# Layer 1's first scores ahead of FFN 0's last two down products, idle products in the prologue, and FFN 0's weights in six loads

## What was changed

Three edits. (1) The last two down products and `finish_0` move from the end of PE's FFN 0 into the first three steps of layer 1's first period, behind that step's two scores; ACT's copy of the sum moves behind the second exponential, DVE's addition into step 3, and the maximum of the last early score moves from behind unit 67 to behind unit 66. FFN 0's buffers are laid out anew, so that the probabilities of the first three heads (`first_heads`) lie on none of them. The two query projections of those steps use bank 7 instead of bank 6. (2) Idle products, 512 columns of a broadcast identity whose result nobody reads, are put on PE in the prologue and in the period with b = -1. (3) The two loads of FFN 0's weights become six, one at the end of each of the periods 0 to 5.

```diff
+LOADED = 6
+FFN_0, FFN_1 = 48, 240
         ffn0 = ExitStack()
+        sbuf("first_heads", [P, 3, KC, SQ], FP32, ffn0)
+        silu0 = sbuf("silu0", [P, 2, BLK], FP32, ffn0)
         w_there = sbuf("w_there", [P, 2 * GROUP, BLK], FP32, ffn0)
-        silu0 = sbuf("silu0", [P, 2, BLK], FP32, ffn0)
...
 # tensor_program
+            def idle_products(m, times):
+                pe.wait_ge(ident_cast, 1)
+                bank_free(m)
+                for _ in range(times):
+                    nc.tensor.matmul(bank[m], ident16[:, :], ident16[:, :].unsqueeze(1).to_broadcast([P, 4, P]), start=True, stop=True)
...
 # period, behind score(n + 1, step)
+                    if n == B and step < LAG:
+                        down_0(NB * UNITS - LAG + step)
+                    if n == B and step == 2:
+                        finish_0(NB - 1, M)
+                    if b < 0:
+                        idle_products(2 * TPAIR + (step >= K_FIRST[0]), 2 if step >= K_FIRST[0] else 3)
...
-                            q_project(n + 2, m, (step,))
+                            q_project(n + 2, M if n == B else m, (step,))
...
 # ffn_0
-                for m in range(NB * UNITS - LAG, NB * UNITS):
-                    down_0(m)
-                finish_0(NB - 1, M)
...
             v_project(1, 5)
+            idle_products(2 * TPAIR, 3)
             x_turn(1, 0)
+            idle_products(2 * TPAIR, 2)
             q_project(1, 1)
+            idle_products(2 * TPAIR, 11)
             for b in range(-1, B):
...
 # scalar_program, period
+                    if n == B and step == 1:
+                        act.wait_ge(u_mul, NB * UNITS)
                     if b >= 0:
                         exponential(n, step)
+                    if n == B and step == 1:
+                        copy_sum_0(NB - 1)
...
 # vector_program, period, ahead of maximum(n + 1, step); then ffn_0
+                    if n == B and step == 3:
+                        add_sum_0(NB - 1, M)
-                    if 37 <= m and m % 2:
+                    if 37 <= m < NB * UNITS - 1 and m % 2:
                         maximum(B, (m - 37) // 2)
-                add_sum_0(NB - 1, M)
+                    if m == NB * UNITS - 2:
+                        maximum(B, STEPS - 1)
...
 # pool_program
-                pool.wait_ge(ld_ffn, FFN_0)
+                pool.wait_ge(ld_ffn, FFN_0 + 16 * (u // LOADED))
...
 # sync_program
-                nc.sync.dma_start(e_nat[:, :, :, :], A["L0_gu"]).then_inc(ld_ffn, 16)
+                load_experts(0)
+            def load_experts(part):
+                u = slice(LOADED * part, min(LOADED * (part + 1), EP + 1))
+                sp.wait_ge(ld_ffn, FFN_0 + 16 * (part - 1))
+                nc.sync.dma_start(e_nat[:, u, :, :], A["L0_gu"][:, u, :, :]).then_inc(ld_ffn, 16)
+            def load_down_0(part):
+                u = slice(LOADED * part, min(LOADED * (part + 1), EP + 1))
+                nc.sync.dma_start(down0[:, u, :], A["L0_down"][:, u, :]).then_inc(ld_down, 16)
...
-                if n == 1:
-                    nc.sync.dma_start(down0[:, :, :], A["L0_down"]).then_inc(ld_down, 16)
+                if n in (1, 2):
+                    load_experts(n)
+                if n in (3, 4, 5):
+                    load_down_0(n - 3)
```

More of the change, by code:

```diff
@@ L77 @@
              5: (1, range(0, 1)), 6: (1, range(1, 2)), 7: (1, range(2, 3)), 8: (1, range(3, 4))}
-FFN_0, FFN_1 = 48, 208
+LOADED = 6
+FFN_0, FFN_1 = 48, 240
 SHARED_EARLY = 5
@@ L620, in ffn_0 @@
                 pe.wait_ge(w_low, EP + 1)
-                pe.wait_ge(ld_down, 16)
+                pe.wait_ge(ld_down, 48)
                 for m in range(NB * UNITS):
@@ L701, in shared_down @@
                 fn = FC[c][1]
-                pe.wait_ge(ld_down, 112)
+                pe.wait_ge(ld_down, 144)
                 pe.wait_ge(su_mul, n + 1)
@@ L931, in period @@
                         if step == 1:
-                            copy_q(n + 2, m)
+                            copy_q(n + 2, M if n == B else m)
                         if step in (6, 8):
@@ L1045, in ffn_0 @@
                     nc.scalar.activation(silu0[:, m % 2, :], bank[m % 2], ACT.Silu).then_inc(silu_done, 1)
-                copy_sum_0(NB - 1)
             def split_gu(u):
```

## The computation

```python
x = x + _L0_xattn_ref(_layernorm(x), ctx, ctx, mask, ...)   # softmax(q k / sqrt(8) + mask) v, then wo
x = x + _L0_ffn_ref(_layernorm(x), ...)                     # 32 experts, the best 8 of a token weighted, one shared
x = x + _L1_xattn_ref(_layernorm(x), ctx, ctx, ...)         # the same attention with rotary q and k
x = x + _L1_ffn_ref(_layernorm(x), ...)                     # 8 experts, the best one, one shared
```

## Where the time went without the edit

| | |
|---|---|
| time, median of 3 runs | 704.29 us (703.99 to 708.37) |
| time of the profiled execution | 704.54 us |
| its span | 703.2 us |
| mean granted clock of TensorE | 0.972 |
| busy: PE, DVE, ACT, POOL | 650.3, 520.5, 400.3, 412.0 us |
| PE's share of the chain that ended last | 73% |

### Its profile

How to read it: one execution, slowest core, us unless ns; L and a number is a source line. 1 busy time by engine, 2 the same in 40 slices (tenths; PEclk the granted TensorE clock), 3 DMA queues, 4 the chain that set the end, 5 groups by cost and what they waited for, 6 DMA issues and landing times.

```text
span 703.2 us, 14101 instructions
## 1 busy us (share of the span) xinstructions
PE 650.3 (92%) x5245; PEld 343.3 (49%) x5245; DVE 520.5 (74%) x933; ACT 400.3 (57%) x567; POOL 412.0 (59%) x613
## 2 busy tenths in 40 slices
PE   4599999999999999999999979999999999898997
PEld 3133343434343667666665633334334343365996
DVE  4788999999888793833554557899998988666453
ACT  2057777778768624322222256787787777644442
POOL 3544658667412256769845582877977744647444
PEclk9659999999999999999999988999999999999999
DMA  5828633641500785675943205555655645104401
GB/s 167 220 84 256 169 125 80 154 123 38 136 2 3 132 188 130 152 162 160 214 126 81 67 24 136 148 147 154 164 150 122 147 109 173 41 24 133 120 31 38
DMA packets 66024, 84.95 MB, mean 121 GB/s; under 512 B 7712, under 2 KB 48560, under 8 KB 64192
## 3 DMA queue, kind: packets, MB, share of 16 engines
q1 hardware_dynamic: 63280, 79.44, 45.3%
q0 software_dynamic: 1760, 3.62, 1.6%
q10 hardware_dynamic: 916, 1.00, 0.6%
HBM read 57.57 MB, written 25.80 MB: 119 GB/s over the span
## 4 chain that ended last, share of the span: by engine, by line
PE 73%; ACT 12%; DVE 6%; POOL 3%; issue 3%; DMA 2%; SPq 1%; ACTq 0%; DVEq 0%; POOLq 0%
PE pair L487 12%; ACT prob L902 10%; PE misc L500 7%; PE outs L607 7%; PE outs L500 7%; PE pair L455 6%; PE pair L355 6%; PE pair L357 5%; PE pair L356 5%; PE misc L408 3%; DVE negmax L1184 2%; PE outs L393 2%; PE outs L439 1%; POOL hid L1844 1%; PE misc L511 1%
## 5 line engine op out<-in xcount | busy, mean ns | idle before, releaser
L1184 DVE TENSOR_REDUCE negmax<-pair 128x2 f32<-128x1024 f32 x256 | 306.2, 1211 | 41.1 <-PE pair L455 36.5
L902 ACT ACTIVATE prob<-pair 128x1024 f32<-128x1024 f32 x256 | 260.0, 1024 | 95.4 <-PE pair L487 90.8
L487 PE MATMUL pair<-qstack,kstack 54*128 54x256 bf16 x1024 | 102.6, 279 | 20.8 <-ACT prob L902 19.3
L455 PE MATMUL pair<-kstack,qstack 51*128 51x512 bf16 (+1 forms) x512 | 103.4, 400 | 8.1 <-DVE negmax L1184 5.2
L1415 DVE TENSOR_TENSOR hid<-pair,silu 128x512 f32<-128x512 f32 x68 | 46.6, 687 | 71.5 <-PE pair L357 53.1
L487 PEld LDWEIGHTS pair<-qstack,kstack 54*128 54x128 bf16 x1024 | 30.2, 95 | 127.9 <-ACT prob L902 102.0
L1045 ACT ACTIVATE silu<-pair 128x512 f32<-128x512 f32 x68 | 40.5, 598 | 87.8 <-PE pair L357 85.8
L500 PE MATMUL outs<-prob,vaug 128*32 128x256 f32 x1024 | 86.2, 402 | 0.0
L500 PE MATMUL misc<-prob,vaug 128*32 128x256 f32 x1024 | 81.0, 391 | 1.6 <-DVE x L1212 1.3
L607 PE MATMUL outs<-hid,down 128*128 128x512 f32 x136 | 69.8, 595 | 1.7 <-POOL hid L1844 1.5
L355 PE MATMUL pair<-xT,eh 128*128 128x512 f32 x136 | 70.3, 517 | 0.0
(11 more groups left out here) (286 smaller groups left out, 1072.5 us busy)
## 6 DMA issues: line engine op xcount, KB each, us to landing
kstack<-k_terms SPq DMA_DIRECT2D x30, 384.0 KB
w_here<-w_rows SPq DMA_DIRECT2D x32, 256.0 KB, 5.2
w_there<-w_rows SPq DMA_DIRECT2D x32, 256.0 KB, 5.2
k_terms<-kparts SPq DMA_DIRECT2D x16, 384.0 KB, 2.6
qstack<-q_terms SPq DMA_DIRECT2D x30, 192.0 KB, 4.9
ctx_nat<-in_ctxT SPq DMA_DIRECT2D x16, 256.0 KB, 3.4
k_terms<-kparts SPq DMA_DIRECT2D x16, 256.0 KB, 2.9
w_nat<-in_L_gu SPq DMA_DIRECT2D x9, 352.0 KB, 3.8
```

The source lines that it names most:

```text
L455: return nc.tensor.matmul(to, qstack[n % 3][rows, g, qt * P:(qt + 1) * P], kstack[n % 3][rows, g, :], start=True, stop=True)
L487: e = nc.tensor.matmul(bank[m + r][:, k * SQ:(k + 1) * SQ], kstack[n % 3][rows, g, (c + k) * P:(c + k + 1) * P], qstack[n % 3][rows, g, :] ...
L902: nc.scalar.activation(prob[:, quad % 2, 2 * g:2 * g + 2, c:c + 2, :].rearrange("p j c q -> p j (c q)"), pair[t_pair(n, step)][:, :, :], A ...
L1184: nc.vector.tensor_reduce(negmax[:, n % 2, 2 * g:2 * g + 2, qt], pair[score_pair(n, step)][:, :, :], AX.X, ALU.max, negate=True).then_inc( ...
```

## Forecast, written ahead of the run

PE, busy nearly all the time, was taken as the bound, its clock at half in two stretches. Gains of 2.6 + 3.0 + 4.0 = 9.6 us off the profiled 704.54 gave 694.9, about 694.8 as median; range 692.5 to 700.

## Measured

New time over old: 0.9929, so faster.

The changed kernel takes 699.2 us (median of 20 runs, 697.03 to 704.18), the kernel before 703.85 (20 runs, 701.89 to 709.79). The ratio is 0.9929, with an interval of 0.9910 to 0.9949: 0.7% faster. The forecast was 694.8 and the range 692.5 to 700.

What follows compares the result with a forecast made beforehand.

Steps and rivals of the forecast that it cites:

- Scores ahead of the down products: End of FFN 0: the new order on PE brings layer 1's fourth exponential 3.0 us earlier, bounds 2.4 to 3.3.
- The clock behind FFN 0: Layer 1's first period, steps 3 to 8: the clock no longer falls to half, 4.05 us gained, 0 as other end.
- the first rival: Behind FFN 0 the clock falls all the same and 4.0 us stay lost: 698.9 us, chance 0.18.
- Idle products: Prologue and period 0: they hold the clock at 1.00, 2.6 us gained, 0.5 of it at the first exponential.
- The second rival: The clock falls in period 0 instead, for about 10 us, losing 4.0 against the 2.6: 698.9 us, chance 0.15.
- Six loads: FFN 0's weight loads, periods 0 to 5: none on the path, cost 0, at most 0.3 us either way.
- no change of the pace in the periods 1 to 7: A sign that would show the forecast right: periods 1 to 7 run at the same pace as before.
- the queries' way through SP: POOL's results pass through SP to later queries; a shorter period tightens this, up to 1 us of waiting allowed.

Runs made afterwards that it cites:

- loads_only: The kernel before with only the six loads of FFN 0's weights added; 705.94 us, ratio 1.0012.
- idle_only: The kernel before with only the idle products in the prologue and the period b = -1 added; 704.14 us, ratio 0.9993.
- before_q_first: The kernel before, SP's queue reordered in layer 1: queries written before the key stack's load, query stack loaded before the maxima; 707.56 us, ratio 1.0037.
- all_mended: q_first_down with nine idle products in period 0's first four steps and none in the last two steps ahead of period 0; 698.61 us, ratio 0.9894.
- scores_idle: The changed kernel without the six loads; 699.52 us, ratio 0.9929 to the kernel before.
- before_hold: The kernel before with seven idle products in steps 1 to 3 of layer 1's first period; 703.52 us, ratio 0.9979.
- q_first: The changed kernel, SP's queue reordered in layer 1: queries written before the key stack's load, query stack loaded before the maxima; 698.77 us, ratio 0.9923.
- q_first_down: q_first with the load of layer 1's down weights moved from period 13 to period 15; 699.66 us, ratio 0.9881.

## Afterwards

### Why the prediction was right, and which terms were off

The direction and the two terms behind FFN 0 came as forecast in the profiled execution, but the time did not. The bounds of the sum were 693 to 696.5; both the profiled 697.62 and the median of 699.2 lie outside them. They lie inside the range only because it took in two rivals at 698.9, and neither of these came in the profiled execution; that the range holds is in part luck. (The sum gives 694.7 rather than 694.8; nothing hangs on it.)

**Scores ahead of the down products: right.** Forecast 3.0 us, measured 3.05. The steps came as laid out: the table load starts 0.02 us behind the SiLU, the second, third and fourth exponentials start 1.85, 3.91 and 5.43 us after the first (forecast 1.7, 4.05, 5.5), down product 67 has no wait, the transposes wait for a copy on ACT (0.38), and the addition on DVE delays no score.

**The clock behind FFN 0: the mechanism right, the size that of one execution.** Forecast 4.05, measured 4.02, and all nine profiles with the new order have 7.68 or 7.69 us from step 3 to step 8, while the clock fell in all five with the old one. So the first rival, that it falls all the same, is refuted as far as nine executions go. The rule on transposes by which it was to come (the Trainium skill, "TensorE: Matmul & The Clock Gate", Part 4: PE-mode transpose) is not decided by it: the four transposes stand between products, with gaps of 0.38 and 0.20 us about them, and there is no stretch of transposes alone. What the profile of before could not tell is that its fall was a long one. From SiLU to step 8 it takes 22.09 us; `loads_only`, `idle_only` and `before_q_first`, with the same order there, take 19.82, 19.86 and 19.28. Against those the new order's 15.02 is worth 4.3 to 4.8 us, not 7.1. In size that would account for the 2.3 us between the difference of the two profiles, 6.92, and that of the medians, 4.65. The runs point elsewhere for the larger part: the profile of before is 0.7 us above the median of its kernel, that of the changed kernel 1.6 below its own, the second fastest of 20. Fourteen of these 20 runs have a lower mean granted clock than the profiled one (0.992 to 0.998), with a median of 700.4 us; the other six have 698.1. The profiles of the variants show where the clock can fall in such runs (period 0, period 14, FFN 1); where it did in these isn't recorded.

**Idle products: 2.2 instead of 2.6, where they hold.** Period 0's six steps took 9.09 (forecast 9.2). Of the 0.5 us at the first exponential 0.06 is left: the last two idle products (38.87, 0.60) stand between the last score and the first transposed ones. `all_mended`, without them, starts 0.3 us earlier than the changed kernel, but the profiles differ by as much among themselves (39.85 to 40.48 with them), and its second exponential, 2.73 us behind the last score ahead of period 0 (38.88), comes hardly earlier than the 2.81 of the changed kernel: DVE's maxima set the pace there, and the prediction had its gain from PE's lengths. The second rival came in a part of the executions: of seven profiles with edit 2 and nothing in period 0, three kept 1.00 and four fell there, at 43.5 to 44.9 us, and lost 0.8 to 2.1 us in the six steps, not the 4.0 of the prediction. Why some fall isn't settled.

**Six loads: right**, nothing. But the sign "no change of the pace in the periods 1 to 7" did not come: all nine profiles with idle products lost 0.5 to 1.5 us there. That the 2.2 us of period 0 are still there at the last SiLU is luck, 0.7 lost and 0.7 back in FFN 0.

**The term that was mis-sized: the queries' way through SP.** The prediction said "a period that is shorter by several us makes that tighter, and I allow up to 1 us of waiting for it", and put 0 into the sum. From step 8 to the first exponential of period 15 it was 2.2 us, and 2.1, 1.8 and 2.2 in `scores_idle`, `idle_only` and `before_hold`, which keep SP's order too. `q_first` and `q_first_down` show the cause: with the queries' writes ahead of the keys' stack and their stack ahead of the maxima, and nothing else changed in layer 1 up to period 12, these waits are gone. With 2.6 lost in place of 0 (2.2 here and 0.4 in the last period) and 2.2 gained in place of 2.6 the sum is 6.65 us, and the profiled execution has 6.92.

Why a margin of some tenths held in `loads_only` and not in `idle_only`, which go through layer 1's first period at the same pace (9.22 and 9.26), stays open. From the issue of the queries' writes to that of the stack it is 6.57 us in the rows of before and 7.01 in those of after: this distance varies by as much as the margin. So the cause of the waits is shown to be SP's order, and what tips them in one execution is not.

### What to carry to other kernels

Before you book a gain, look for what arrives just in time: a load with 4.1 us to land that needs 3.9 shows as no wait at all, and takes back a part of what the stage ahead of it saves. A clock term read from one profile is one draw; read the same distance in several executions before it goes into a sum in full. Removing the chain of single operations held the clock behind FFN 0 in nine profiles of nine; idle products ahead of period 0 held it there in three of seven.

### What the runs showed of the hardware that was not expected

The cost of a short wait on TensorE can be several times its length: 1.59 us of waiting in `q_first` were followed by 10.2 us at a granted clock of 0.50 (1.2 GHz), which lost 3.6 us more, and 1.75 us in `all_mended` by 3.4 us, which lost 1.7 more. The 2.94 us in the prologue before were followed by half clock too. Not each such wait has that sequel: the 1.26 us behind a DVE addition in layer 1's last period (596.95) had none in this profile or in any other here, nor had the 1.87 us of `before_q_first` in period 12.

The same place of the same order falls for different lengths in different executions: behind FFN 0 for 10.2 us in the profile before, for 6.8 in `idle_only`, `loads_only` and `before_q_first`, and for 3.4 in `before_hold`, which has idle products there.

A small load can land late among bulk: the maxima (two loads of 6 KB, issued behind both stacks) were used 7.4 us after their issue in `q_first`, with layer 1's down weights right behind them (551.96), and 6.9 us after it in `q_first_down`, where these came two periods later. So between these two profiles the bulk behind them makes half a microsecond, and in period 12 of `before_q_first` they were used 7.6 us after their issue with no bulk right behind them in SP's queue.
